# Two transformer layers on one core: the copies of the widest turned tile are put first in their slot

**Profile.** One profiled execution on the slowest core, in us unless ns is written; L12 is line 12 of the kernel. 1 busy time (PEld: TensorE's weight loads), 2 busy tenths in 40 slices (PEclk: granted clock), 3 DMA queues, 4 the chain that ended last, 5 costly groups with the idle time before them and its releaser, 6 DMA issues. The chain is left out here.

```text
span 4277.1 us, 104960 instructions
## 1 busy us (share of the span) xinstructions
PE 3890.3 (91%) x37020; PEld 2548.5 (60%) x37020; DVE 3029.5 (71%) x8824; ACT 2582.6 (60%) x6210; POOL 2442.8 (57%) x3890
## 2 busy tenths in 40 slices
PE   3999999999999999999999999859799999999998
PEld 1565656655656556665565566436466666666666
DVE  4676776776777767767766776773678778778776
ACT  2656656556566566565565665402477777777776
POOL 2657557566576575565665765556445445554552
PEclk8999999999999999999999999869899999999999
DMA  4323334334243243333342432114423324233230
GB/s 129 80 75 87 79 75 93 78 87 95 59 106 78 73 91 77 77 90 80 85 95 60 105 79 66 50 54 105 77 46 58 59 50 67 51 56 61 48 59 22
DMA packets 171590, 316.58 MB, mean 74 GB/s; under 512 B 24768, under 2 KB 115200, under 8 KB 165760
## 3 DMA queue, kind: packets, MB, share of 16 engines
q1 hardware_dynamic: 165952, 300.43, 32.6%
q0 software_dynamic: 3968, 5.25, 0.7%
q10 hardware_dynamic: 1152, 4.19, 0.3%
HBM read 126.43 MB, written 32.36 MB: 37 GB/s over the span
## 5 line engine op out<-in xcount | busy, mean ns | idle before, releaser
L1514 POOL TENSOR_SCALAR l_prob_wo<-l_prob_wo,l_recip_g 128x384 f32<-128x384 f32 (+3 forms) x768 | 927.2, 1218 | 295.3 <-DVE l_recip_g L990 291.6
L2068 DVE TENSOR_REDUCE l_neg_max<-l_bank 128x1 f32<-128x512 f32 x1024 | 680.3, 684 | 241.7 <-PE l_bank L1907 239.0
L2220 ACT ACTIVATE l_pts<-l_bank 128x512 f32<-128x512 f32 x1024 | 593.0, 596 | 296.6 <-PE l_bank L1922 287.7
L1333 ACT ACTIVATE l_prob_wo<-l_prob_wo,l_neg_max_g 128x128 f32<-128x128 f32 (+3 forms) x1024 | 571.2, 559 | 321.5 <-DVE l_neg_max_g L984 315.6
L971 DVE CUSTOM_DVE_ANT_0 l_bank<-l_bank,l_mask 128x128 f32<-128x128 f32 (+3 forms) x1024 | 500.8, 500 | 319.1 <-PE l_bank L632 311.1
L1325 ACT ACTIVATE l_pts<-l_bank 128x128 f32<-128x128 f32 (+3 forms) x1024 | 437.3, 436 | 416.3 <-PE l_bank L650 399.9
L984 DVE CUSTOM_DVE_ANT_0 l_prob_wo<-l_bank,l_bias 128x128 f32<-128x128 f32 (+3 forms) x1024 | 475.7, 483 | 280.1 <-PE l_bank L683 257.7
L694 PE MATMUL l_bank<-ident,l_prob_wo 128*128 128x128 f32 x2560 | 433.6, 285 | 80.4 <-POOL l_prob_wo L1514 36.5
L694 PEld LDWEIGHTS l_bank<-ident,l_prob_wo 128*128 128x128 f32 x2560 | 294.4, 143 | 314.6 <-issue 182.4
L1907 PE MATMUL l_bank<-next_ks,l_qs 96*128 96x512 bf16 x1024 | 393.2, 384 | 29.6 <-DVE l_neg_max L2068 23.0
L1922 PEld LDWEIGHTS l_bank<-l_qs,next_ks 128*128 128x128 bf16 x4096 | 303.7, 97 | 181.1 <-ACT l_pts L2220 30.6
(11 more groups left out here) (275 smaller groups left out, 8128.4 us busy)
## 6 DMA issues: line engine op xcount, KB each, us to landing
l_bias<-bias SPq DMA_DIRECT2D x128, 512.0 KB, 4.4
l_qs<-parts SPq DMA_DIRECT2D x384, 64.0 KB
l_qs<-l_qs SPq DMA_DIRECT2D x90, 256.0 KB
l_x<-in_x SPq DMA_DIRECT2D x32, 512.0 KB, 4.5
l_kT<-l_bias SPq DMA_DIRECT2D x128, 128.0 KB, 3.3
l_qT<-l_arena SPq DMA_DIRECT2D x128, 128.0 KB, 3.1
l_qT<-l_bias SPq DMA_DIRECT2D x128, 128.0 KB, 3.0
l_prob_wo<-in_Wo SPq DMA_DIRECT2D x15, 1024.0 KB, 4.8
```

Of the source, the lines that this page charges most:

```text
L1333: nc.scalar.activation(prob[qt][:, i, :], prob[qt][:, i, :], ACT.Exp, bias=neg_max_g[:, k:k + 1], scale=-1.0, accum_out=sums_g[:, k:k + 1] ...
L1514: nc.gpsimd.tensor_scalar(prob[qt][:, i, :], prob[qt][:, i, :], recip_g[:, k:k + 1], None, ALU.mult).then_inc(s.g_scaled, 1)
L2068: nc.vector.tensor_reduce(neg_max[:, n % (2 * UNITS):n % (2 * UNITS) + 1], S[n % SB][:, :], AX.X, ALU.max, negate=True).then_inc(s.max_rea ...
L2220: nc.scalar.activation(pts[:, q % 2, u % H, :, :], TB[u % 2][:, :].rearrange("p (j q) -> p j q", j=NT), ACT.Exp, scale=DS ** -0.5).then_in ...
```

**Timings so far.**

| what | value |
|---|---|
| median of 3 runs | 4273.82 us (4273.34 to 4278.05) |
| the profiled execution | 4279.19 us, span 4277.1 us |
| TensorE matmuls busy | 3890.3 us (91%) |
| VectorE busy | 3029.5 us (71%) |
| ScalarE busy | 2582.6 us (60%) |
| GpSimd busy | 2442.8 us (57%) |
| stretch of 65 us in a grouped half (1180 to 1245 us) | TensorE 60.16, VectorE 46.93, ScalarE 45.08, GpSimd 51.67 us busy |

**Reference program.**

```python
Q = (x @ Wq).reshape(Bx, Tx, H_Q, D_HEAD).transpose(0, 2, 1, 3)
K = (x @ Wk).reshape(Bx, Tx, H_KV, D_HEAD).transpose(0, 2, 1, 3)
V = (x @ Wv).reshape(Bx, Tx, H_KV, D_HEAD).transpose(0, 2, 1, 3)
...
scores = jnp.einsum('bhqd,bhkd->bhqk', Q, K_rep) / scale
...
scores = scores + polarity_bias[None] + (1.0 - gtp[None]) * NEG
attn = jax.nn.softmax(scores, axis=-1)
out = jnp.einsum('bhqk,bhkd->bhqd', attn, V_rep)
out = out.transpose(0, 2, 1, 3).reshape(Bx, Tx, H_Q * D_HEAD)
return out @ Wo
```

**Change tried.** In front of the maximum (VectorE) and the exponential (ScalarE) now stand the copies of pairs with `p % 4 == 3`, whose tile is 512 wide. The copies of the other pairs stay where they were. The last widest pair of a batch is copied in the next frame, by lines that the diff does not touch.

```diff
+        def wide(p):
+            return p % NT == NT - 1
...
                     if there(f):
                         if r < 64:
                             row_max(UNITS * f + r)
+                        if r >= 71 and r % 2 and wide((r - 71) // 2):
+                            copy_g(f, (r - 71) // 2)
                         if r >= 64:
                             biased_max(f, (r - 64) // 2, r % 2)
                         if r >= 67 and r % 2:
                             reciprocal_g(f, (r - 67) // 2)
-                        if r >= 71 and r % 2:
+                        if r >= 71 and r % 2 and not wide((r - 71) // 2):
                             copy_g(f, (r - 71) // 2)
...
                             place(QUADS * f + 15)
+                        if r >= 72 and r % 2 == 0 and wide((r - 72) // 2):
+                            copy_g(f, (r - 72) // 2)
                         if r >= 65:
                             exponentials_g(f, (r - 65) // 2, (r - 65) % 2)
-                        if r >= 72 and r % 2 == 0:
+                        if r >= 72 and r % 2 == 0 and not wide((r - 72) // 2):
                             copy_g(f, (r - 72) // 2)
```

**Outcome.** The kernel now needs 1.1% more time.

The changed kernel takes 4323.68 us (median of 4 runs, 4322.11 to 4327.47) against 4275.93 us of the kernel before in the same runs: ratio 1.0111, 95% interval 1.0095 to 1.0127, so about 48 us slower. The range given, 4238 to 4310, does not hold it.

A forecast was written before the change was run, and what follows sets the result against it. The prediction took TensorE to set the pace in the grouped half. From 4273.8 us it took 15 us for earlier copies and added 13 us for delays, giving about 4272 us, with 4238 to 4310 holding it 8 times in 10.

The forecast's parts named there:

- TensorE sets the pace and an ordinary group has nothing to gain: Grouped half: TensorE waits only 80.4 us before turning, 19.1 us before score matmuls; ordinary groups' copies already start at turning's end.
- the maximum comes 1.5 us later behind about 0.85 us of idle time: VectorE, ordinary group: the 384-wide pair's maximum starts behind the copy, 1.5 us later; VectorE idles about 0.85 us.
- this delay is mostly absorbed, at 0.2 us in 64 places, 13 us in all: Cost of later maxima, reciprocals and GpSimd scalings: 0.2 us at each of 64 places, 13 us.
- about 15 us come back where the copy had been late: Groups with other VectorE work in the slot: up to 0.55 us at 48 places, 26 us, about 15 us expected.
- it could end on the other side, at about 4318 us, by way of GpSimd's scaling in most groups: Delayed maximum reaches GpSimd's scaling, then turning matmuls: 0.4 us in each of 112 groups; slower by over 0.2%: chance 0.34.

**Why the prediction was wrong.**

**The main cause.** VectorE goes through its program in order. Put first in its slot, the copy makes it wait until TensorE has turned the tile, 0.89 us in an ordinary group, with a maximum and a reciprocal ready behind it, and all its later work in the group comes late. Idle time ahead of the 512-wide copies rose from 3.3 to 68.3 us over the run. With the reciprocal put ahead of the copy it was 25.2 us and the kernel only 0.23% slower; with the maximum put ahead of it, 30.7 us and 0.34%; with the copy first of all, 68.3 us and 1.11%. In the group of slots 84 to 87 the last maximum came 0.84 us later and the stretch between two sets of score matmuls behind it grew by 0.84 us as well; with the reciprocal or the maximum ahead of the copy both were 0.36 to 0.39 us. Moving ScalarE's copies alone changed nothing beyond the noise (ratio 0.9995, 0.998 to 1.0011), though ScalarE then waited 100.3 us ahead of them. The Trainium skill, "PSUM — Partial Sum Buffer", section "Engine vs sequencer instructions", says that the queues of ScalarE, VectorE and GpSimd are strict first in, first out. The trace agrees: in the 0.89 us of waiting, the maximum whose scores stood ready did not pass the copy.

**That TensorE sets the pace and an ordinary group has nothing to gain: right.** The copy there began 0.70 us after the turning before and after the change.

**That the maximum comes 1.5 us later behind about 0.85 us of idle time: right.** It was 1.57 us, behind 0.89 us.

**That this delay is mostly absorbed, at 0.2 us in 64 places, 13 us in all: this step failed.** It was set without looking at how much room the next scores and GpSimd's scaling had, and it measured about 55 us, not 13. In the group with rotary products between the maxima, the last maximum had come only 0.57 us ahead of the next score matmuls; it now came 0.29 us after their start, and the stretch to the next scores grew from 4.72 to 5.56 us. In another group GpSimd's scaling of the 384-wide pair started 1.19 us later against the scores of its group, and the turning behind it waited 0.43 us. Read from one set of scores to the next, three stretches of a batch lost 0.65 to 0.84 us each, three smaller ones 0.49 us together, and the end of the half about 0.7 us: 3.5 us per batch, 55 us over 16 batches. With the gain of the next paragraph taken off, a batch grew from 167.8 to 170.8 us, and 16 such batches give 48 us, the whole loss. The tight places were few, but they came back in every batch.

**That about 15 us come back where the copy had been late: mis-sized.** One stretch became 0.42 us shorter per batch, 7 us over 16 batches, and it was not one of those picked for a scaling or statistics step on VectorE. The gain came from ScalarE's copy, which the prediction had not priced: the stretch was shorter by 0.42 us with ScalarE's copies alone moved, and by nothing with VectorE's copy alone put ahead of the reciprocal. About three of seven groups did have a late copy on VectorE, and there it came 0.2 to 0.9 us earlier against the turning, but no stretch of theirs became shorter.

**That it could end on the other side, at about 4318 us, by way of GpSimd's scaling in most groups: the size came near (4323.68 us), the way only in part.** Its 0.4 us at each of 112 places is close to the mean, but that is partly luck: some groups lost nothing, another 0.84 us. Late scaling was one path, score matmuls that wait for a late maximum the other; TensorE's idle time before the scores rose from 19.1 to 33.2 us. In the group with the rotary products the rise of 0.84 us, 13 us over 16 batches, is the maximum's; how the rest of the 48 us divides between the two paths is not settled, as both start from the same wait on VectorE.

**What was not seen at all:** the two halves of the change need each other. With VectorE's copies alone in front the kernel took 4422.62 us (ratio 1.0339), because the late maximum held ScalarE's exponential, ScalarE's copy stood behind that, and TensorE waited 1.38 us for it in such a group. ScalarE's half, worth nothing clear of the noise alone, takes about 94 us off the loss of the other half (142 us alone, 48 us together).

**What to carry to other kernels.**

Before an instruction is moved to the front of its slot on an engine that works in order, read when its input is ready: if it would wait there, all the work behind it pays the wait, and only work that is put in front can fill it. What the wait costs depends on what stands behind it: VectorE's 68.3 us cost 48 us, ScalarE's 100.3 us nothing that could be measured. Then measure the room of everything behind it, place by place, instead of taking one mean for what is absorbed; the tightest places repeat in every batch. An idle engine in the mean (VectorE was busy 71%) says nothing about that room.

**What was not expected of the hardware.**

TensorE's granted clock fell behind some of its waits and not behind others of like length. With only VectorE's copies in front, the stretches around the 1.38 us wait read as follows (stretch, its length, busy time of TensorE, its weight loads, VectorE, ScalarE and GpSimd, granted clock, DMA share, GB/s):

```profile
1270.00:1276.00 6.00, 5.56 (x38) 3.60 (x36) 2.89 (x11) 2.55 (x8) 3.29 (x3) 1.00 0.54 81
1276.00:1277.40 1.40, 0.09 (x1) 0.00 (x0) 1.36 (x7) 1.25 (x4) 1.11 (x2) 1.00 0.21 27
1277.40:1280.00 2.60, 2.53 (x19) 1.46 (x19) 1.26 (x5) 2.30 (x9) 2.60 (x3) 0.75 0.31 63
1280.00:1282.00 2.00, 2.00 (x11) 1.35 (x11) 0.66 (x6) 1.47 (x5) 1.84 (x2) 0.50 1.07 326
1282.00:1284.00 2.00, 2.00 (x11) 1.72 (x11) 1.27 (x6) 0.37 (x1) 2.00 (x3) 0.97 1.01 199
```

TensorE had waited 0.44 us shortly before (to 1275.79), was busy 0.09 of 1.40 us, then ran for some microseconds partly at the lower of its two levels (0.50, 1.2 GHz) although it was busy nearly all the time, and came back. In the same grouped half the clock also fell behind waits of 0.44 and 1.39 us (to 1240.41) and of 0.44 and 1.38 us (to 1318.73), and some 5 us behind one of 1.99 us (to 1300.75). Behind single waits of 1.15 us (to 1254.59 and 1291.55) and 1.37 us (to 1266.03) it stayed at 1.00. The changed kernel has a wait of 1.35 us (to 1255.17), and its clock stays at 1.00 from 1160 to 1345 us, as that of the kernel before does; its mean over the run is no lower (0.978 against 0.976). So no clock was lost with the whole change. How much of the larger loss with VectorE's half alone is the clock's and how much the waits' was not separated; its mean clock over the run is 0.966 against 0.978 in the changed kernel.
